# Rows of probabilities divided by their sums on ScalarE before they are transposed, and the norm's bias on GpSimd

## The diff under test

The inverse sum is taken for each unit alone (`linv k.u`), and a new step of ScalarE, `sc`, multiplies the unit's row of weights by it in place, ahead of the transposes, which now wait for `p_scaled`. The steps `lw`, `lc` and `a` and the buffer `attended` go. `ahi` reads the PV bank itself, and `alo`, which was a step of GpSimd between buffers in SBUF, is one of VectorE that reads that bank. The norm's bias (`nbias` on VectorE) becomes a third small operation of GpSimd's `rstd`: it multiplies the pair (-1, mean) by the inverse deviation, so both factors of the norm have the other sign, and the gain in the tables has it too. All the orders and bank numbers are new; among them, the loads of the scanned integer weights (`scan`) now stand ahead of the first weight tile (`w0`), and `Q0` stands behind down3, where it stood behind down2.

```diff
             if kind == "PV":
-                pe.wait_ge(a_done, a[0] * TILES + a[1] + 1)
-            if kind == "lw":
-                pe.wait_ge(spread_copied, a[0] + 1)
+                pe.wait_ge(a_low_done, a[0] * TILES + a[1] + 1)
...
-                    pool.tensor_tensor(veps[:, r % 2, :], moments[:, r % 2, :, 1], eps_col[:, :].to_broadcast([P, REP]), ALU.add).then_inc(veps_done, 1)
+                    pool.tensor_tensor(veps[:, r % 2, :], moments[:, r % 2, :, 2], eps_col[:, :].to_broadcast([P, REP]), ALU.add).then_inc(veps_done, 1)
                     pool.wait_ge(veps_done, r + 1)
                     pool.tensor_tensor(rstd[:, r % 2, :], veps[:, r % 2, :], minus_half[:, :].to_broadcast([P, REP]), ALU.pow).then_inc(rstd_done, 1)
+                    pool.wait_ge(rstd_done, r + 1)
+                    pool.tensor_tensor(turned_norm[:, r % 2], moments[:, r % 2, :, 0:2],
+                                       rstd[:, r % 2, :].rearrange("p (h o) -> p h o", o=1).to_broadcast([P, REP, 2]), ALU.mult).then_inc(turned_norm_done, 1)
...
-                if kind == "alo":
-                    kq, = a
-                    pool.wait_ge(a_high_done, kq + 1)
-                    pool.tensor_tensor(packed(aT[:, kq % A_RING, 1]), packed(attended[:, kq % A_RING]), packed(aT[:, kq % A_RING, 0]),
-                                       ALU.subtract).then_inc(a_low_done, 1)
...
-                    act.wait_ge(nbias_done, r + 1)
+                    act.wait_ge(turned_norm_done, r + 1)
...
-                                              bias=nbias[:, r % 2, h:h + 1], scale=rstd[:, r % 2, h:h + 1])
+                                              bias=turned_norm[:, r % 2, h, 1:2], scale=turned_norm[:, r % 2, h, 0:1])
...
-                if kind == "lc":
-                    kq, = a
-                    if kq >= A_RING:
-                        act.wait_ge(a_low_done, kq - A_RING + 1)
-                    act.wait_ge(spread, kq + 1)
-                    act.copy(by_unit(attended[:, kq % A_RING]), bank(("lw", a)).rearrange("p (u h n) -> p u h n", u=QUAD, h=REP)).then_inc(spread_copied, 1)
+                if kind == "sc":
+                    k, u = a
+                    n = k * BLOCKS + u
+                    here = weights(k, u, 0, u + 1)
+                    act.wait_ge(linv_done, n + 1)
+                    act.activation(here, here, ACT.Copy, scale=linv[:, n:n + 1]).then_inc(p_scaled, 1)
                 if kind == "ahi":
                     kq, = a
+                    k, tile = divmod(kq, TILES)
                     if kq >= A_RING:
                         act.wait_ge(o_done, kq - A_RING + 1)
-                    act.wait_ge(a_done, kq + 1)
-                    act.copy(packed(aT[:, kq % A_RING, 0]), packed(attended[:, kq % A_RING])).then_inc(a_high_done, 1)
+                    act.wait_ge(pv_done, t_index(k, tile, last_block(tile)) + 1)
+                    act.copy(by_unit(aT[:, kq % A_RING, 0]), attended(kq)).then_inc(a_high_done, 1)
...
+                        if of == 1:
+                            dve.tensor_tensor(placed[:, 0], gain.to_broadcast([P, n, 2, HALF]), cosine, ALU.mult)
+                        else:
+                            for side in range(2):
+                                dve.scalar_tensor_tensor(placed[:, 0, :, side, :], gain[:, :, side, :].to_broadcast([P, n, HALF]), -1.0, rope[:, :, 0, :],
+                                                         ALU.mult, ALU.mult)
...
-                        for to, by in ((placed[:, 1], gain), (spare, shift)):
+                        for to, by, sign in ((placed[:, 1], gain, 1.0 if of == 1 else -1.0), (spare, shift, 1.0)):
...
-                        last = dve.bn_aggr(moments[:, r % 2, h, :], stats[:, r % 2, h, :])
+                        last = dve.bn_aggr(moments[:, r % 2, h, 1:3], stats[:, r % 2, h, :])
                     last.then_inc(moments_done, 1)
-                if kind == "nbias":
-                    r, = a
-                    dve.wait_ge(rstd_done, r + 1)
-                    dve.scalar_tensor_tensor(nbias[:, r % 2, :], moments[:, r % 2, :, 0], -1.0, rstd[:, r % 2, :],
-                                             ALU.mult, ALU.mult).then_inc(nbias_done, 1)
...
-                if kind == "a":
+                if kind == "linv":
+                    k, u = a
+                    n = k * BLOCKS + u
+                    dve.wait_ge(exp_done, n + 1)
+                    dve.reciprocal(linv[:, n:n + 1], lsum[:, n:n + 1]).then_inc(linv_done, 1)
+                if kind == "alo":
                     kq, = a
-                    k, tile = divmod(kq, TILES)
-                    dve.wait_ge(spread_copied, kq + 1)
-                    dve.wait_ge(pv_done, t_index(k, tile, last_block(tile)) + 1)
-                    here = by_unit(attended[:, kq % A_RING])
-                    dve.tensor_tensor(here, bank(("PV", (k, tile, 0))).rearrange("p (u h n) -> p u h n", u=QUAD, h=REP), here, ALU.mult).then_inc(a_done, 1)
-                if kind == "linv":
-                    kq, = a
-                    at = slice(kq * QUAD, (kq + 1) * QUAD)
-                    dve.wait_ge(exp_done, (kq + 1) * QUAD)
-                    dve.reciprocal(linv[:, at], lsum[:, at]).then_inc(linv_done, 1)
+                    dve.wait_ge(a_high_done, kq + 1)
+                    dve.tensor_tensor(by_unit(aT[:, kq % A_RING, 1]), attended(kq), by_unit(aT[:, kq % A_RING, 0]), ALU.subtract).then_inc(a_low_done, 1)
...
-                    pe.wait_ge(exp_done, k * BLOCKS + (tile + 1) * QUAD)
+                    pe.wait_ge(p_scaled, k * BLOCKS + (tile + 1) * QUAD)
...
-                if kind == "lw":
-                    kq, = a
-                    pe.wait_ge(linv_done, kq + 1)
-                    for u in range(QUAD):
-                        column = linv[:, kq * QUAD + u:kq * QUAD + u + 1]
-                        last = pe.transpose(here[:, u * P:(u + 1) * P], column.to_broadcast([P, P]), ident[:, :])
-                    last.then_inc(spread, 1)
```

Of the orders, from the first group of heads on (TensorE, then ScalarE):

```diff
-S0.5.1@1 S0.6.0@3 S0.6.1@4 S0.7.0@5 S0.7.1@0 T0.0.0@2 T0.0.1@1 Q1.0@3 T0.0.2@4 Q1.1@5 lw0@0 T0.0.3@2 PV0.0.0@1
...
+S0.6.0@5 S0.6.1@2 S0.7.0@1 S0.7.1@3 T0.0.0@0 T0.0.1@4 Q1.0@5 Q1.1@2 PV0.0.0@1 PV0.0.1 T0.0.2@3 T0.0.3@0 T0.1.0@4
...
-exp0.3 exp0.4 whi41 whi42 whi43 exp0.5 thi0.0.0 thi0.0.1 exp0.6 thi0.0.2 exp0.7 norm10.0 norm10.1 thi0.0.3 thi0.1.0
...
+exp0.3 sc0.0 sc0.1 sc0.3 sc0.2 exp0.4 exp0.5 sc0.4 thi0.0.0 thi0.0.1 exp0.6 exp0.7 sc0.5 sc0.7 sc0.6 norm10.0 norm10.1
```

More of the change, by code:

```diff
@@ L93 @@
 PE_ORDER, BANK = order_in_banks("""
[L94 to L97, removed]
@@ L103 @@
[L103 to L107, removed]
@@ L108 @@
-T3.0.0@2 T3.0.1@5 O4 T3.0.2@0 T3.0.3@4 O5 T3.1.0@1 lw6@3 PV3.0.0@2 T3.1.1@5 T3.1.2@0 T3.1.3@3 PV3.0.1 PV3.0.2 PV3.0.3
-PV3.1.0@4 lw7@1 PV3.1.1 T3.1.4@5 T3.1.5@2 T3.1.6@1 PV3.1.2 T3.1.7@0 PV3.1.3 PV3.1.4 PV3.1.5 PV3.1.6 PV3.1.7 O6 O7
+xturn0@0 xturn1@1 K0@2 xturn2@3 K1@4 V0@5 xturn3@0 V1@1 V2@3 K2@2 K3@0 xturn4@4 xturn5@5 V3@1 V4@4 turn0@5 K4@2 K5@3
+xturn6@1 xturn7@5 turn1@4 V5@0 V6@1 V7@5 turn2@4 K6@0 K7@1 count0@2 turn3@4 branch0 turn4@2 gu0@3 gu1@5 gu2@0 turn5@3
+gu3@5 down0 down1 gu4@0 gu5@5 turn6@4 down2 down3 Q0.0@1 Q0.1@2 gu6@0 gu7@5 down4 down5 gu8@1 gu9@0 down6 down7 gu10@5
@@ new lines @@
+down8 turn7@2 turn8@1 turn9@0 down9 S0.0.0@3 down10 S0.1.0@4 S0.2.0@5 S0.3.0@2 S0.4.0@1 S0.4.1@3 S0.5.0@0 S0.5.1@4
+S0.6.0@5 S0.6.1@2 S0.7.0@1 S0.7.1@3 T0.0.0@0 T0.0.1@4 Q1.0@5 Q1.1@2 PV0.0.0@1 PV0.0.1 T0.0.2@3 T0.0.3@0 T0.1.0@4
+T0.1.1@5 PV0.0.2 T0.1.2@3 T0.1.3@0 T0.1.4@4 PV0.0.3 PV0.1.0@5 PV0.1.1 T0.1.5@3 PV0.1.2 T0.1.6@2 T0.1.7@0 PV0.1.3
+PV0.1.4 turn10@4 PV0.1.5 PV0.1.6 PV0.1.7 turn11@3 S1.0.0@2 S1.1.0@0 S1.2.0@4 S1.3.0@2 S1.4.0@0 S1.4.1@3 S1.5.0@4 O0 O1
+S1.5.1@2 S1.6.0@1 T1.0.0@0 T1.0.1@3 S1.6.1@5 S1.7.0@4 S1.7.1@2 Q2.0@1 Q2.1@5 T1.0.2@4 PV1.0.0@2 T1.0.3@0 PV1.0.1
@@ new lines @@
+T1.1.0@3 PV1.0.2 T1.1.1@4 PV1.0.3 T1.1.2@0 T1.1.3@1 T1.1.4@3 PV1.1.0@4 PV1.1.1 PV1.1.2 T1.1.5@0 T1.1.6@1 turn12@5
+PV1.1.3 T1.1.7@3 PV1.1.4 PV1.1.5 PV1.1.6 S2.0.0@0 PV1.1.7 S2.1.0@5 turn13@1 S2.2.0@3 S2.3.0@2 S2.4.0@0 S2.4.1@1
+S2.5.0@5 S2.5.1@3 O2 O3 S2.6.0@2 T2.0.0@0 S2.6.1@1 T2.0.1@5 T2.0.2@3 S2.7.0@4 S2.7.1@2 Q3.0@1 Q3.1@4 PV2.0.0@2 PV2.0.1
+T2.0.3@0 T2.1.0@5 T2.1.1@3 PV2.0.2 T2.1.2@1 PV2.0.3 T2.1.3@0 PV2.1.0@5 PV2.1.1 T2.1.4@3 T2.1.5@1 T2.1.6@0 PV2.1.2
+PV2.1.3 turn14@4 T2.1.7@3 PV2.1.4 PV2.1.5 PV2.1.6 PV2.1.7 S3.0.0@1 S3.1.0@0 S3.2.0@3 turn15@4 S3.3.0@1 S3.4.0@0
@@ L110 @@
+S3.4.1@3 S3.5.0@4 S3.5.1@1 S3.6.0@0 S3.6.1@3 S3.7.0@4 S3.7.1@1 O4 T3.0.0@2 T3.0.1@0 T3.0.2@3 T3.0.3@4 O5 PV3.0.0@1
+PV3.0.1 PV3.0.2 T3.1.0@5 T3.1.1@2 T3.1.2@0 PV3.0.3 T3.1.3@3 T3.1.4@4 T3.1.5@5 PV3.1.0@2 PV3.1.1 PV3.1.2 T3.1.6@0
+T3.1.7@3 PV3.1.3 PV3.1.4 PV3.1.5 PV3.1.6 PV3.1.7 O6 O7
 """)
 ACT_ORDER = order("""
-kvhi0 kvhi1 xhi0 kvhi2 kvhi3 xhi1 kvhi4 kvhi5 kvhi6 xhi2 kvhi7 scan0 vhi0 scan1 vhi1 xhi3 norm0.0 norm0.1 norm1.0
-norm1.1 scan2 scan3 whi0 scan4 xhi4 vhi2 xhi5 scan5 scan6 vhi3 scan7 norm2.0 norm2.1 vhi4 scan8 vhi5 hi0 scan9 xhi6
@@ L115 @@
```

(80 more changed lines are left out.)

16 lines of the change are left out of this document (4 added, 12 removed).

## The program it belongs to

```python
xn = _layernorm(x)                                   # x: (2, 1024, 512)
qkv = jnp.einsum('bsh,oh->bso', xn, w_qkv)           # 16 query heads, 4 heads of keys and values, D = 128
q = _layernorm(q, qn_g, qn_b); k = _layernorm(k, kn_g, kn_b)
q = q * cos + _rotate_half(q) * sin; k = k * cos + _rotate_half(k) * sin
scores = jnp.einsum('bhqd,bhkd->bhqk', q, k) / jnp.sqrt(D)
scores = jnp.where(causal, -jnp.inf, scores)
weights = jax.nn.softmax(scores, axis=-1)
attn = jnp.einsum('bhqk,bhkd->bhqd', weights, v)
s = jnp.einsum('bsd,od->bso', attn, w_o)
g = _silu(_qlinear(_silu(_qlinear(xn, wq_gate, s_gate)) * _qlinear(xn, wq_up, s_up), wq_down, s_down))
out = x + s * g                                      # _qlinear: integer weights less 128, times a scale a row
```

## Baseline

| | before |
|---|---|
| median of 3 runs | 231.78 us (231.66 to 232.57) |
| the profiled execution's own time | 229.72 us |
| its span on the slowest core (core 2) | 227.9 us |
| spans of the eight cores | 224.7 to 227.9 us |
| PE / DVE / ACT / POOL busy, of the span | 93% / 72% / 75% / 62% |
| the chain that ended last: PE / DMA / DVE / POOL / ACT | 63% / 13% / 10% / 3% / 3% |

### Its profile

One profiled execution on the slowest core, in us unless ns is written; L12 is line 12 of the kernel. 1 busy time (PEld: TensorE's weight loads), 2 busy tenths in 40 slices (PEclk: granted clock), 3 DMA queues, 4 the chain that ended last, 5 costly groups with the idle time before them and its releaser, 6 DMA issues.

```text
span 227.9 us, 3994 instructions; the slowest of 8 cores (224.7 to 227.9 us)
## 1 busy us (share of the span) xinstructions
...
## 2 busy tenths in 40 slices
...
DMA packets 17593, 32.50 MB, mean 143 GB/s; under 512 B 1952, under 2 KB 2080, under 8 KB 17568
## 3 DMA queue, kind: packets, MB, share of 16 engines
...
## 4 chain that ended last, share of the span: by engine, by line
PE 63%; DMA 13%; DVE 10%; POOL 3%; ACT 3%; issue 3%; SPq 3%; DVEq 0%; ACTq 0%; POOLq 0%
PE work L913 11%; PE work L854 10%; PE work L933 8%; PE work L865 7%; PE y_ps L953 7%; DMA xin<-in_x 6%; PE work L887 5%; PE work L921 4%; DMA w_raw<-in_wq 4%; DMA scan<-in_wu 4%; PE y_ps L957 3%; PE y_ps L900 3%; PE work L872 3%; POOL w_low L533 2%; DVE nbias L727 2%
## 5 line engine op out<-in xcount | busy, mean ns | idle before, releaser
L533 POOL TENSOR_TENSOR w_low<-w_raw,w_high 128x512 fp32r<-128x512 f32 x32 | 41.1, 1306 | 20.5 <-ACT w_high L597 20.5
L854 PE MATMUL work<-kv_high,xT 128*128 128x512 f32 x128 | 34.2, 401 | 0.0
L933 PE MATMUL work<-pT,values 128*128 128x512 f32 (+3 forms) x144 | 32.0, 359 | 1.0 <-DVE pT L789 0.5
L574 ACT ACTIVATE rot<-work,nbias,rstd 128x128 f32<-128x128 f32 x64 | 24.7, 471 | 6.5 <-DVE nbias L727 6.5
L789 DVE TENSOR_TENSOR pT<-work,pT 128x512 fp32r<-128x512 f32 (+3 forms) x48 | 24.2, 547 | 7.5 <-ACT pT L633 7.4
L623 ACT ACTIVATE pbuf<-pbuf,least 128x128 f32<-128x128 f32 (+7 forms) x32 | 24.7, 773 | 4.7 <-DVE least L782 4.7
L854 PEld LDWEIGHTS work<-kv_high,xT 128*128 128x128 f32 x128 | 24.0, 192 | 5.2 <-ACT xq L556 0.4
L913 PE MATMUL work<-keys,q 128*128 128x512 f32 (+3 forms) x144 | 28.1, 345 | 0.0
L933 PEld LDWEIGHTS work<-pT,values 128*128 128x128 f32 x144 | 23.0, 189 | 4.3 <-DVE pT L789 1.6
L913 PEld LDWEIGHTS work<-keys,q 128*128 128x128 f32 x144 | 22.9, 189 | 2.3
L561 ACT ACTIVATE scan<-scan,minus_center 128x1024 f32<-128x1024 int32 (+1 forms) x17 | 19.4, 1142 | 4.8 <-DMA scan<-in_wd 2.2
(11 more groups left out here) (107 smaller groups left out, 464.3 us busy)
## 6 DMA issues: line engine op xcount, KB each, us to landing
...
```

The costliest lines, as they stand in the source:

```text
L533: pool.tensor_tensor(w_place(i, "low"), w_place(i, "raw"), w_place(i, "high"), ALU.subtract).then_inc(w_low_done, 1)
L574: last = act.activation(rot[:, r % ROT_RING, h * D:(h + 1) * D], src[:, h * D:(h + 1) * D], ACT.Identity, bias=nbias[:, r % 2, h:h + 1], s ...
L854: last = pe.matmul(here, xT[:, n % XT_RING, xp, c, :], (kv_high, kv_low)[wp][:, of, c, :], start=c == 0 and xp == wp == 0, stop=c == KC - ...
L933: last = pe.matmul(out_t[:, QUAD * P - width:], values[:, j, vp, k * D:(k + 1) * D], pT[:, n % PT_RING, pp, 0:width], start=j == 0 and vp ...
```

## Timing with the edit

Slower: a run takes 1.1% more time than it did.

The changed kernel takes 233.0 us (median of 12 runs) against 231.48 us before (median of 12): 1.0108 of the time before, with an interval of 1.0067 to 1.015. It is slower by 1.1%, where 229.0 us were forecast.

What follows compares the result with a forecast made beforehand. TensorE was taken to bound the kernel in the attention. Spreads -3.5, norm's bias -0.5 and new TensorE waits +1.2 sum to -2.8 us, from 231.78 to 229.0 us, range 226.3 to 232.6.

Steps and rivals of the forecast that it cites:

- TensorE bounds this part: Attention of four groups of heads, 104 to 223 us: TensorE bounds the kernel, busy 117.28 of 119 us.
- The eight spreads of inverse sums: TensorE, attention: removing eight spreads (32 transposes of a column), 0.44 us each on the chain, gives back 3.5 us.
- The norm's bias on GpSimd: Norm chain: GpSimd's small product replaces VectorE's bias of 0.86 us each; the shorter chain gives 0.5 us.
- ScalarE, fuller by 20 us: Attention: 32 scalings bring ScalarE from 88 to 108 of 119 us, slack 6 us; 1.2 us of new TensorE waits.
- The new orders put other products into the gap: TensorE, attention: other products fill the gap while transposes wait for exponential, reciprocal and scaling; 1.2 us of new waits expected.
- The strongest way to the other side: Attention: ScalarE late, 1.7 us per group, 6.8 us against 4.0 won, ends at 234.6 us; slower by over 0.5%: 0.16.

## Afterwards

### Why the prediction was wrong

The main cause of the slower time is a collision of GpSimd and VectorE that the new orders set up three times. The second query tile of a group of heads is rotated by VectorE in two steps with both operands in SBUF; in the changed kernel GpSimd begins the low parts of the output weights (SBUF to SBUF) just then. Four of the six steps take 1.64 to 1.75 us in place of 0.7 us (the other two 0.87 and 1.29 us), and TensorE, which comes to the transposes of that tile with nothing left to do, waits 0.96, 2.01 and 1.48 us at the three of them. One more wait for GpSimd at each of the three places, which does nothing but keep those low parts behind the rotation, took the changed kernel from 233.0 to 227.74 us, 1.2% under the kernel before instead of 1.1% over it. With most of the rotation of those three tiles left out instead, the changed kernel took 229.19 us.

The steps of the forecast, one by one:

- **TensorE bounds this part.** Right. From the first transposes of weights to the end ("this part" below; means of the eight cores) the kernel needs 115.0 us before and 117.7 us after, while TensorE's waits in it grow from 1.5 to 7.0 us.
- **The eight spreads of inverse sums were worth 3.5 us.** Too large, as far as the runs tell, though it was not run alone. Less TensorE's waits this part takes 113.5 us before and 112.9 us with only the norm changed. With the spreads gone as well, and the scalings left out, it takes 110.7 us in the orders of before: 2.2 us less. In the new orders, complete and with GpSimd held back, it takes 109.9 us, so the new orders may save another 0.8 us beside the waits.
- **The norm's bias on GpSimd was worth 0.5 us.** Right in its direction and too small by a factor of five: alone in the kernel before it won 2.5 us (228.04 us, 0.9894 of before). The forecast took the mean of 0.86 us for the cost of such a step. The six in this part took 0.17 us on VectorE where GpSimd was idle and 0.56 to 1.27 us beside a GpSimd instruction, against 0.20 us each on GpSimd now. What they held up were ScalarE's norms: 6.5 us of its waits before, 3.2 us with only this changed. So the same collision that slows the changed kernel was in the kernel before too, and this part of the change removes it there.
- **ScalarE, fuller by 20 us, would be the danger, at 1.2 us of new waits.** This is the step that failed, in its size and in its place. ScalarE did fill up (88 to 103 of 119 us), but TensorE waits only 0.3 us for a scaling, and with all 32 scalings left out the changed kernel took 235.28 us, no less. The new waits came to 5.5 us in place of 1.2 us. At the transposes of rotated tiles, behind VectorE, they grew from 0.2 to 5.5 us, 4.5 us of it at the three second tiles; all other waits together stayed at 1.3 to 1.5 us. The forecast looked at the busy time of each engine and did not ask which steps of GpSimd and VectorE the new orders set side by side.
- **The new orders put other products into the gap.** They do, and they have to: with the scalings set by hand into the orders of before the kernel took 251.52 us, 16.6 us of TensorE's waits for them among it, against 231.74 us without. What the orders that hide them did not allow for was the slow rotation.
- **The strongest way to the other side** was named as late high parts and late rows from ScalarE. The time did end on that side, by 1.5 us and not by 2.8, but another way.

The sum as it came out for this part, where 117.7 - 115.0 = +2.7 us were measured: +5.5 us for the waits, about +0.8 us for the granted clock, -2.2 us for the spreads, -0.8 us with the new orders, and -0.6 us for what the norm's bias won beside the waits (113.5 - 112.9). The two terms for spreads and orders are differences of single traces and split what no run takes apart for certain. The clock's term is the difference between the changed kernel's 110.7 us without waits and the 109.9 us with GpSimd held back, where the same instructions run. It is borne out by the cores: behind the 2.01 us wait the granted clock fell on four of the eight, and there the 18 score products that follow take 4.8 to 5.0 us, against 3.5 to 3.6 us on the four others and in the kernel with GpSimd held back.

What GpSimd and VectorE do to each other is told by the Trainium skill too. Its page "SBUF — State Buffer", section "Who interferes with whom", says that a VectorE instruction with two inputs in SBUF contends with a GpSimd instruction that reads SBUF. The section "Summary: rules for kernel authors" of that page of the Trainium skill says that the second of the two to issue is blocked until the first has finished. The runs agree. A step on one column took 1.22 us beside a low part and ended within 0.02 us of its end, as one would expect of waiting and not of slow reading; VectorE's low parts of the query and attended tiles, which read one operand from PSUM, took their usual 0.67 to 0.69 us beside seven low parts of GpSimd in a row.

What is left open: with GpSimd held back, all the rest of the change together is worth little beyond the norm's bias alone (0.9883 against 0.9894 of before, intervals that overlap). What the spreads and the new orders save is given back for the greater part as waits, 2.5 us against 0.2 us: 1.0 us in two waits for the first query tile of the groups 2 and 3, which is rotated beside GpSimd's products of the twist, and 1.5 us in three waits for ScalarE (0.67 and 0.29 us) and for a low part (0.55 us). Whether an order exists that has neither was not tried, and neither was giving TensorE other products ahead of those transposes, as the kernel before does.
